# Second normalization split between GpSimd and VectorE in a fused embedding, attention and feed-forward kernel

## The chip, the cores and the metric

The kernel runs on one core of a Trainium2 chip. A core has five engines that run their own instruction streams and meet at semaphores: TensorE (PE; its weight loads are listed as PEld), VectorE (DVE), ScalarE (ACT), GpSimd (POOL) and SyncE (SP), which here issues the DMAs. The metric is the device time of one execution in microseconds (us), the median of several runs.

## The reference

64 images of 3 x 224 x 224 pixels and 64 texts of 32 tokens x 256 go through an embedding and one transformer layer; the result is 64 x 228 x 256, in float32.

```python
patches = 196 patches of 16 x 16 x 3 = 768 numbers, for each image
h = patches @ W_embed + b_embed + pos_embed          # 196 rows of 256
h = concatenate([h, txt], axis=1)                     # 228 rows
h = h + attention(layernorm(h))                       # 16 heads of 16, causal; @ Wo.T + bo
h = h + ffn(layernorm(h))                             # 256 -> 1024 -> gelu -> 256
# layernorm: (x - mean) / sqrt(var + 1e-5)
# ffn: both weight matrices made ternary (-1, 0, 1); each linear layer first divides
#      its input row by (rms(row) + 1e-8)
```

For the second normalization and the RMS division of the first feed-forward layer this gives one scale for each row: 1 / (sqrt(var) + sqrt((var + 1e-5) * 1e-16)), and one bias, -mean * scale.

## The kernel before

**Work.** The images are taken in 32 pairs. The 228 rows of an image stand as two blocks of 114, so that the small statistics of a pair are 114 x 4 numbers (two blocks of two images). The loop runs over 33 steps t; in step t pair t is embedded, normalized and multiplied into queries and keys, the maxima of the scores of pair t-1 are found, the attention of pair t-2 is done, and pair t-3 gets the output projection, the second normalization and the feed-forward layers. An ending follows, in which the last two pairs, P = 30 and L = 31, are finished with nothing of a later pair beside them.

**Order.** Each step has six rounds, k = 0 to 5. Each engine has a function `step` that calls what it has to do in each round, in an order written out by hand; nothing is reordered later. `A`, `Bm`, `Cc` and `Dd` say that pairs t, t-1, t-2 and t-3 exist. Every engine runs its instructions in that order, so that one that waits holds all behind it.

**Scores.** The four banks of `score` hold one unit of work at a time, and two kinds alternate: in each round TensorE writes the rows' scores of pair t-1 (`scores_rows`, read by VectorE's maxima, lines 979 to 984) and then the columns' scores of pair t-2 (`scores_columns`, read by ScalarE's exponential, line 677). So the columns of a round wait for VectorE's maxima of that round, and the next round's rows wait for the exponential. In the listings `score<-km,qm` are rows and `score<-qm,km` are columns. GpSimd zeroes what the causal mask excludes in the exponential's result (`causal`, line 1209), and TensorE multiplies that with the values (`pvps<-pr,vp`).

**Second normalization of pair t-3.** In round 0 TensorE makes the output projection, and VectorE adds the residual, takes the moments and writes three vectors `ve2`: the variance, (var + 1e-5) * 1e-16, and -mean (`second_moments`, lines 1136 to 1138). GpSimd, behind the mask of round 0, takes two square roots as powers (line 1234, 114 x 8), adds them (1236), takes the reciprocal as a power of -1 (1238) and multiplies for the bias `nb2` (1240); that is `scale_of`. ScalarE waits for `nb2` at the head of round 1 and writes the normalized rows `xn` (line 726, four instructions); behind them it has a copy of `pvps` (746) and round 1's exponential (677). TensorE transposes `xn` at the end of round 1 (`dense<-ident,xn`, line 366), and round 2 begins with rows' scores, followed by the feed-forward's first layer (`dense<-xT_hi,wup`).

**First normalization of pair t.** It has the same shape: GpSimd takes one power (line 1261, 114 x 4) in round 3, and VectorE makes the bias `nb1` from it (`bias_of`, line 1020), ahead of round 4's maxima.

**Pixels.** Float32 products are made from a high part and a low part. For the pixels of pair t+1, ScalarE writes the high parts of both halves (line 653) in round 3; the low parts, input minus high, are made in round 4: half 0 by VectorE (`pixels_lo`, line 927), half 1 by GpSimd behind the addition of `bo` to the rows (lines 1271, 1217). SyncE loads the next pixels into a half when its low part is done.

**Ending.** VectorE's list has, for pair P: the second moments, then `collect(L, 0)`, which waits for DMAs that repack the attention's output (lines 937 and 940), then the low parts of the transposed rows. GpSimd's `scale_of(P)` stands between two masks.

Of the kernel before, what the change touches and what calls it, by code (L numbers as in the profile page):

```python
# [6 lines left out]
ALU = mybir.AluOpType  # L7
# [56 lines left out]
def build(nc, x, txt, w_embed, b_embed, pos, wqkvo, bo, w_upT, w_downT, out):  # L64
    with ExitStack() as ctx:
# [3 lines left out]
        def sem(name):  # L69
# [25 lines left out]
        exps = sb("exps", [R, 4, 4], F32)  # L95
# [21 lines left out]
        ve2 = sb("ve2", [R, 3, 4], F32)  # L117
        pw2 = sb("pw2", [R, 3, 4], F32)
# [38 lines left out]
                                        "mv2", "x2t", "gl", "ss", "fin", "w", "we", "wa", "tsum", "tbound", "tbelow", "tern"]}  # L157

        p = {n: sem("p_" + n) for n in ["mask", "bo", "rstd1", "pw2", "nb2", "acc", "ss", "w"]}
# [486 lines left out]
        def _(eng):  # L646
# [112 lines left out]
            def step(t, hs):  # L759
# [3 lines left out]
                for k in range(ROUNDS):  # L763
# [3 lines left out]
                    if Dd and k == 1:  # L767
                        if began(t - 4):
                            eng.wait_ge(pe["x2t"], count(2, t - 4, 2))
                        eng.wait_ge(pe["xt"], count(2, t - 1, 2))  # L770
                        normalized(h[0:R, (hs + 1) % 4], xn, sc2[:], nb2, a["xn2"], p["nb2"], t - 3)
# [51 lines left out]
            def ending():  # L823
# [6 lines left out]
                normalized(h[0:R, P % 4], xn, sc2[:], nb2, a["xn2"], p["nb2"], P)  # L830
# [16 lines left out]
                normalized(h[0:R, L % 4], xn, sc2[:], nb2, a["xn2"], p["nb2"], L)  # L847
# [15 lines left out]
        def _(eng):  # L863
# [3 lines left out]
            for i, e in enumerate((-0.5, 0.5, 0.5, -1.0)):  # L867
                eng.memset(exps[:, i], e)
# [176 lines left out]
            def step(t, hs):  # L1045
                u = hs % 2
                A, Bm, Cc, Dd = live(t), live(t - 1), live(t - 2), live(t - 3)
                for k in range(ROUNDS):
                    if Bm and k == 1:
                        maxima_unit(t - 1, k, (0,))  # L1050
# [13 lines left out]
                    if Bm:  # L1064
                        maxima_unit(t - 1, k, (1,) if k == 1 else (0, 1))
# [50 lines left out]
                    if Dd and k == 4:  # L1116
                        final(t - 3, (hs + 1) % 4, 0)
                    if A and k == 5:
# [8 lines left out]
            def second_moments(pair):  # L1127
# [5 lines left out]
                if began(pair - 1):  # L1133
                    eng.wait_ge(p["nb2"], count(1, pair - 1, 1))
                mean, var = [mv2[:, :, i:i + 1].rearrange("p j o -> p (j o)") for i in range(2)]
                nc.vector.tensor_copy(ve2[:, 0], var)
                ts(ve2[:, 1], var, EPS, RMS_EPS * RMS_EPS, ALU.add, ALU.mult)
                ts(ve2[:, 2], mean, -1.0, None, ALU.mult).then_inc(v["ve2"], 1)
# [7 lines left out]
            def ending():  # L1146
                maxima_in_queries(L, L % 2, 1)
                second_moments(P)
                collect(L, 0)
                lo_part("x2t", 0, xT2[0], xT2[1], P)  # L1150
# [12 lines left out]
                gelu_lo(P, 7)  # L1163
                lo_part("x2t", 0, xT2[0], xT2[1], L)
# [23 lines left out]
        def _(eng):  # L1188
# [23 lines left out]
            def pixels_lo(pair):  # L1212

                eng.wait_ge(p["bo"], count(4, pair - 1, 4))
                apart(eng)
                eng.wait_ge(a["pix"], count(2, pair, 2))
                tt(pT[1][:, 1], xin[:, 1], pT[0][:, 1].bitcast(F32), ALU.subtract).then_inc(s_low[1], 1)
                eng.wait_ge(s_low[1], count(1, pair, 1))

# [9 lines left out]
            def scale_of(pair):  # L1229

                eng.wait_ge(v["ve2"], count(1, pair, 1))
                if began(pair - 1):
                    eng.wait_ge(a["xn2"], count(4, pair - 1, 4))
                tt(pw2[:, 0:2], ve2[:, 0:2], exps[:, 1:3], ALU.pow).then_inc(p["pw2"], 1)  # L1234
                eng.wait_ge(p["pw2"], count(3, pair, 1))
                tt(pw2[:, 2], pw2[:, 0], pw2[:, 1], ALU.add).then_inc(p["pw2"], 1)
                eng.wait_ge(p["pw2"], count(3, pair, 2))
                tt(sc2[:], pw2[:, 2], exps[:, 3], ALU.pow).then_inc(p["pw2"], 1)  # L1238
                eng.wait_ge(p["pw2"], count(3, pair, 3))
                tt(nb2[:], ve2[:, 2], sc2[:], ALU.mult).then_inc(p["nb2"], 1)  # L1240
# [7 lines left out]
            def step(t, hs):  # L1248
                A, Dd = live(t), live(t - 3)
                for k in range(ROUNDS):  # L1250
# [6 lines left out]
                    if A and k == 3:  # L1257
# [3 lines left out]
                        tt(rstd1[:], ve1[:], exps[:, 0], ALU.pow).then_inc(p["rstd1"], 1)  # L1261
                    pair, gi = columns_of(t, k)
# [76 lines left out]
```

## Time and profile before

| what | value |
|---|---|
| median of 3 runs | 1902.83 us (1902.46 to 1904.61) |
| the profiled execution's own time | 1904.38 us |
| its span in the trace | 1902.7 us |
| VectorE busy | 1378.3 us (72%) |
| ScalarE busy | 1191.4 us (63%) |
| GpSimd busy | 896.5 us (47%) |
| chain of work that ended last | PE 75%, ACT 9%, POOL 7% |
| one step of the steady part | 56.65 us (rows of round 2 start at 823.81, the step after at 880.46) |

Busy times are sums over the whole span; an engine can be busy for long and still be the one that is waited for. The chain is followed back from the last instruction, at each step to what released it. "Idle before" is the time in which an engine did nothing just before an instruction, with the instruction that let it go on.

### The profile page before, as it was taken

The page shows a single profiled execution, that of the slowest core. Times are in us where ns is not written, and L with a number is a line of the kernel's source. Part 1 is how long each engine was busy: PE and PEld are TensorE (multiplying, and loading weights), DVE is VectorE, ACT ScalarE, POOL GpSimd, SP SyncE. Part 2 cuts the span into 40 slices and gives each one's busy share as a digit, 9 for nine tenths or more (in the row PEclk, how much of TensorE's full clock was granted, in tenths as well). Part 3 has the DMA queues.
Part 4 walks back from the last instruction along what each step waited for, and adds up shares of the span by engine and source line. Part 5 has one row for each costly group of instructions (what it writes and reads, how often), then busy time and mean ns, then how long its engine had stood idle before and what let it go on. Part 6 is the DMA issues. An engine that isn't in the chain of part 4 may idle for free.

```text
span 1902.7 us, 54960 instructions
## 1 busy us (share of the span) xinstructions
PE 1793.1 (94%) x23170; PEld 1485.8 (78%) x23170; DVE 1378.3 (72%) x2242; ACT 1191.4 (63%) x1728; POOL 896.5 (47%) x776
## 2 busy tenths in 40 slices
PE   5789999999999999999999999999999999999886
PEld 5678777788787788787788877778877778878665
DVE  5678777678777778777777777777877767877645
ACT  3456666666766666766656767666666666666543
POOL 2234544454545455545445454445454445454424
PEclk8899999999999999999999999999999999999888
DMA  4111111111101111101111101111111111100010
GB/s 172 33 43 50 32 33 50 53 51 50 39 27 50 51 53 50 48 17 49 50 53 50 49 19 47 49 53 50 49 31 35 49 53 50 50 25 15 22 30 24
DMA packets 64941, 85.96 MB, mean 45 GB/s; under 512 B 14306, under 2 KB 55750, under 8 KB 64440
## 3 DMA queue, kind: packets, MB, share of 16 engines
q1 hardware_dynamic: 64696, 82.44, 14.0%
q8 instruction: 184, 3.01, 0.7%
q14 instruction: 61, 0.50, 0.1%
HBM read 45.03 MB, written 14.94 MB: 32 GB/s over the span
## 4 chain that ended last, share of the span: by engine, by line
PE 75%; ACT 9%; POOL 7%; issue 4%; DVE 2%; DMA 1%; SPq 1%; ACTq 0%; POOLq 0%; DVEq 0%
PE dense L318 45%; PE score L318 20%; PE pvps L318 6%; ACT pr L677 6%; POOL pw L1234 2%; ACT xn L726 2%; POOL pr L1209 2%; PE dense L355 2%; POOL sc L1238 2%; PE dense L538 1%; PE dense L366 1%; ACT cxraw L746 1%; DMA h<-txt 1%; POOL acc L1227 0%; SPq L284 0%
## 5 line engine op out<-in xcount | busy, mean ns | idle before, releaser
L1209 POOL TENSOR_SCALAR_AFFINE_SELECT pr<-pr 114x1368 f32<-114x1368 f32 x190 | 248.9, 1310 | 585.2 <-ACT pr L677 585.1
L677 ACT ACTIVATE pr<-score 114x1824 f32<-114x1824 f32 x190 | 320.8, 1688 | 61.0 <-PE score L318 60.7
L979 DVE TENSOR_REDUCE mx<-score 114x4 f32<-114x912 f32 x192 | 211.8, 1103 | 100.1 <-PE score L318 100.0
L1227 POOL TENSOR_TENSOR acc<-acc,sq 128x456 f32<-128x456 f32 x190 | 241.2, 1269 | 23.1 <-POOL acc L1227 0.4
L951 DVE TENSOR_TENSOR gl<-g 128x456 f16<-128x456 f32 x256 | 226.5, 931 | 19.6 <-ACT g L686 15.8
L318 PE MATMUL score<-km,qm 32*114 32x228 f32 (+1 forms) x4096 | 202.7, 323 | 39.5 <-ACT pr L677 39.5
L318 PE MATMUL dense<-wdn,g 128*114 128x256 bf16 x992 | 228.4, 278 | 1.5 <-ACT g L686 1.1
L318 PE MATMUL dense<-wdn,gl 128*114 128x256 bf16 x992 | 223.2, 273 | 0.0
L318 PE MATMUL score<-qm,km 32*114 32x228 f32 (+1 forms) x4096 | 203.1, 323 | 16.1 <-DVE mx L981 8.1
L318 PEld LDWEIGHTS score<-km,qm 32*114 32x114 f32 x4096 | 157.1, 174 | 77.6 <-issue 61.9
L746 ACT ACTIVATE cxraw<-pvps 128x456 f32<-128x456 f32 x128 | 69.7, 545 | 230.2 <-PE pvps L318 230.2
L318 PEld LDWEIGHTS score<-qm,km 32*114 32x114 f32 x4096 | 156.3, 174 | 60.5 <-issue 51.5
L318 PE MATMUL pvps<-pr,vp 114*32 114x228 f32 x4048 | 174.8, 313 | 0.9 <-POOL pr L1209 0.5
L931 DVE TENSOR_TENSOR xT_lo<-dense,xT_hi 128x456 f16<-128x456 f32 x64 | 37.5, 627 | 179.6 <-ACT xT_hi L657 179.6
L686 ACT ACTIVATE g<-dense 128x456 f32<-128x456 f32 x256 | 141.3, 552 | 26.9 <-PE dense L318 26.6
L318 PEld LDWEIGHTS pvps<-pr,vp 114*32 114x32 f32 x4048 | 110.6, 109 | 56.5 <-issue 14.2
L726 ACT ACTIVATE xn<-h,nb,sc 114x256 f32<-114x256 f32 x128 | 66.6, 590 | 137.4 <-POOL nb L1240 137.4
L318 PE MATMUL dense<-pT_hi,we_hi 128*128 128x392 f32 x384 | 141.5, 368 | 9.9 <-DVE we_lo L888 9.9
L318 PE MATMUL dense<-xT_hi,wup 128*128 128x456 f16 x512 | 142.6, 361 | 3.3 <-DVE xT_lo L931 3.2
L694 ACT ACTIVATE sq<-g 128x456 f32<-128x456 f32 x256 | 141.9, 581 | 3.2 <-POOL acc L1227 3.2
L318 PE MATMUL dense<-xT_lo,wup 128*128 128x456 f16 x512 | 142.0, 360 | 0.0
L984 DVE TENSOR_REDUCE mx<-score 114x8 f32<-114x912 f32 x128 | 140.6, 1098 | 0.0
(136 smaller groups left out, 4249.6 us busy)
## 6 DMA issues: line engine op xcount, KB each, us to landing
xin<-x SPq DMA_DIRECT2D x64, 588.0 KB, 5.0
cxraw<-cxraw SPq DMA_DIRECT2D x512, 28.5 KB, 1.8
out<-h SPq DMA_DIRECT2D x64, 228.0 KB
rs<-cxraw SPq DMA_DIRECT2D x256, 28.5 KB, 1.8
h<-txt SPq DMA_DIRECT2D x32, 64.0 KB, 3.4
km<-wqkvo SPq DMA_DIRECT2D x1, 1024.0 KB, 11.0
h<-w_upT SPq DMA_DIRECT2D x1, 1024.0 KB, 11.7
km<-w_embed SPq DMA_DIRECT2D x1, 768.0 KB, 5.3
```

The source lines that it names most:

```text
L318: return nc.tensor.matmul(*args, **kw)
L355: last = nc.tensor.transpose(ps[0:w, b * D + m * 128:b * D + m * 128 + 128], hT[:, m, c0:c0 + w], ident[:])
L677: act(probs(pair, q), score[0:R, :, 0:4 * R], ACT.Exp, scale=float(HD) ** -0.5).then_inc(a["exp"], 1)
L686: act(g[:, m], bank_of("up", m)[:, 0:T2], ACT.Gelu).then_inc(a["gelu"], 1)
L694: act(sq[:, m % 4], g[:, m], ACT.Square).then_inc(a["sq"], 1)
L726: act(dst[:, j * D:j * D + D], src[:, j * D:j * D + D], ACT.Identity, bias=bias[:, j:j + 1], scale=scale[:, j:j + 1]).then_inc(s_out_, 1)
L746: act(raw[:, k % 2].rearrange("p y s -> p (y s)"), pvps[:, 0:T2], ACT.Copy).then_inc(a["raw"], 1)
L951: tt(gl[:, m], g[:, m], hi_view(g[:, m]), ALU.subtract).then_inc(v["gl"], 1)
L979: nc.vector.tensor_reduce(mx[:, m, 1, x:128:32], score[0:R, :, 0:2 * R], AX.X, ALU.max)
L984: nc.vector.tensor_reduce(mx[:, third // 2, 0].rearrange("p (i y d) -> p i y d", i=4, y=2)[:, :, :, 0], score[0:R, :, 2 * R:4 * R].rearran ...
L1209: nc.gpsimd.affine_select(out=blocks, in_=blocks, compare_op=ALU.is_ge, fill=0.0, base=0, pattern=[[0, 4], [0, n], [1, R]], channel_multip ...
L1227: tt(acc[:], sq[:, 0] if m == 1 else acc[:], sq[:, m % 4], ALU.add).then_inc(p["acc"], 1)
```

## The change

The second normalization's two powers (now line 1240) move ahead of round 0's mask on GpSimd and become the only part of it there. The sum, the reciprocal (now a reciprocal instruction, not a power) and the bias (from the mean itself) go to VectorE, in a new `scale_of` that stands at the head of round 1, ahead of that round's maxima. ScalarE waits for VectorE's semaphore in place of GpSimd's. VectorE no longer writes -mean in `second_moments`. In the ending, `scale_of(P)` stands on VectorE behind `collect(L, 0)`, and `scale_of(L)` behind the last two low parts of pair P's gelu. The low part of pixel half 1 moves from GpSimd to VectorE, behind the first `final` of round 4. The splitting of round 1's maxima into two calls had no instruction between them and goes without effect on the order.

```diff
...
-        ve2 = sb("ve2", [R, 3, 4], F32)
-        pw2 = sb("pw2", [R, 3, 4], F32)
+        ve2 = sb("ve2", [R, 2, 4], F32)
+        pw2 = sb("pw2", [R, 2, 4], F32)
+        den2 = sb("den2", [R, 4], F32)
...
-                        normalized(h[0:R, (hs + 1) % 4], xn, sc2[:], nb2, a["xn2"], p["nb2"], t - 3)
+                        normalized(h[0:R, (hs + 1) % 4], xn, sc2[:], nb2, a["xn2"], v["nb2"], t - 3)
...
-            for i, e in enumerate((-0.5, 0.5, 0.5, -1.0)):
+            for i, e in enumerate((-0.5, 0.5, 0.5)):
...
                 for k in range(ROUNDS):
-                    if Bm and k == 1:
-                        maxima_unit(t - 1, k, (0,))
+                    if Dd and k == 1:
+                        scale_of(t - 3)
...
                     if Bm:
-                        maxima_unit(t - 1, k, (1,) if k == 1 else (0, 1))
+                        maxima_unit(t - 1, k)
...
                     if Dd and k == 4:
                         final(t - 3, (hs + 1) % 4, 0)
+                    if A and t + 1 < NPAIR and k == 4:
+                        pixels_lo(t + 1, 1)
...
                 eng.wait_ge(v["mv2"], count(4, pair, 4))
                 if began(pair - 1):
-                    eng.wait_ge(p["nb2"], count(1, pair - 1, 1))
-                mean, var = [mv2[:, :, i:i + 1].rearrange("p j o -> p (j o)") for i in range(2)]
+                    eng.wait_ge(p["pw2"], count(1, pair - 1, 1))
+                var = mv2[:, :, 1:2].rearrange("p j o -> p (j o)")
                 nc.vector.tensor_copy(ve2[:, 0], var)
-                ts(ve2[:, 1], var, EPS, RMS_EPS * RMS_EPS, ALU.add, ALU.mult)
-                ts(ve2[:, 2], mean, -1.0, None, ALU.mult).then_inc(v["ve2"], 1)
+                ts(ve2[:, 1], var, EPS, RMS_EPS * RMS_EPS, ALU.add, ALU.mult).then_inc(v["ve2"], 1)
+
+            def scale_of(pair):
+
+                eng.wait_ge(p["pw2"], count(1, pair, 1))
+                tt(den2[:], pw2[:, 0], pw2[:, 1], ALU.add).then_inc(v["den2"], 1)
+                eng.wait_ge(v["den2"], count(1, pair, 1))
+                if began(pair - 1):
+                    eng.wait_ge(a["xn2"], count(4, pair - 1, 4))
+                nc.vector.reciprocal(sc2[:], den2[:]).then_inc(v["sc2"], 1)
+                eng.wait_ge(v["sc2"], count(1, pair, 1))
+                bias_of(mv2, sc2[:], nb2, v["nb2"])
...
                 second_moments(P)
                 collect(L, 0)
+                scale_of(P)
                 lo_part("x2t", 0, xT2[0], xT2[1], P)
...
@@ -1161,6 +1175,7 @@
                 second_moments(L)
                 gelu_lo(P, 6)
                 gelu_lo(P, 7)
+                scale_of(L)
...
-            def pixels_lo(pair):
-
-                eng.wait_ge(p["bo"], count(4, pair - 1, 4))
-                apart(eng)
-                eng.wait_ge(a["pix"], count(2, pair, 2))
-                tt(pT[1][:, 1], xin[:, 1], pT[0][:, 1].bitcast(F32), ALU.subtract).then_inc(s_low[1], 1)
-                eng.wait_ge(s_low[1], count(1, pair, 1))
...
-            def scale_of(pair):
-
+            def variance_powers(pair):
                 eng.wait_ge(v["ve2"], count(1, pair, 1))
                 if began(pair - 1):
-                    eng.wait_ge(a["xn2"], count(4, pair - 1, 4))
-                tt(pw2[:, 0:2], ve2[:, 0:2], exps[:, 1:3], ALU.pow).then_inc(p["pw2"], 1)
-                eng.wait_ge(p["pw2"], count(3, pair, 1))
-                tt(pw2[:, 2], pw2[:, 0], pw2[:, 1], ALU.add).then_inc(p["pw2"], 1)
-                eng.wait_ge(p["pw2"], count(3, pair, 2))
-                tt(sc2[:], pw2[:, 2], exps[:, 3], ALU.pow).then_inc(p["pw2"], 1)
-                eng.wait_ge(p["pw2"], count(3, pair, 3))
-                tt(nb2[:], ve2[:, 2], sc2[:], ALU.mult).then_inc(p["nb2"], 1)
+                    eng.wait_ge(v["den2"], count(1, pair - 1, 1))
+                tt(pw2[:], ve2[:], exps[:, 1:3], ALU.pow).then_inc(p["pw2"], 1)
...
+                    if Dd and k == 0:
+                        variance_powers(t - 3)
                     pair, gi = columns_of(t, k)
                     if live(pair):
                         causal(pair, gi)
-                    if Dd and k == 0:
-                        scale_of(t - 3)
...
                                ALU.add).then_inc(p["bo"], 1)
-                    if A and t + 1 < NPAIR and k == 4:
-                        pixels_lo(t + 1)
...
             def ending():
                 causal(L, 2)
-                scale_of(P)
+                variance_powers(P)
                 causal(L, 3)
                 causal(L, 4)
                 causal(L, 5)
                 for m in range(1, 4):
                     accumulate(P, m)
-                scale_of(L)
+                variance_powers(L)
                 for m in range(4, 8):
...
```

`bias_of(mv, rstd, nb, semaphore)` is unchanged: one VectorE instruction, (mean * -1) * rstd.

GpSimd, from round 0 of a steady step on. Before (`pr` the masks, `pw`, `sc`, `nb` the second normalization):

```order
L1209 AFFINE_SELECT pr<-pr 114x4x342 [waits a_exp]
L1234 TENSOR_TENSOR pw<-ve,exps 114x8 [waits a_xn2,v_ve2]
L1236 TENSOR_TENSOR pw<-pw 114x4 [waits p_pw2]
L1238 TENSOR_TENSOR sc<-pw,exps 114x4 [waits p_pw2]
L1240 TENSOR_TENSOR nb<-ve,sc 114x4 [waits p_pw2]
L1209 AFFINE_SELECT pr<-pr 114x4x342 [waits a_exp]
```

and after:

```order
L1240 TENSOR_TENSOR pw<-ve,exps 114x8 [waits v_den2,v_ve2]
L1224 AFFINE_SELECT pr<-pr 114x4x342 [waits a_exp] x2
L1234 TENSOR_TENSOR acc<-sq 128x456 [waits pe_ss,a_sq]
L1234 TENSOR_TENSOR acc<-acc,sq 128x456 [waits p_acc,a_sq] x2
L1224 AFFINE_SELECT pr<-pr 114x8x114 [waits a_exp]
```

The power stands ahead of the first mask, and three instructions are gone; the two masks now follow each other, with nothing of the normalization between them.

VectorE, from the end of round 0 to round 1's maxima of a steady step (`mx`). Before:

```order
L1136 COPY ve<-mv 114x4 [waits p_nb2,v_mv2]
L1137 TENSOR_SCALAR ve<-mv 114x4
L1138 TENSOR_SCALAR ve<-mv 114x4
L979 TENSOR_REDUCE mx<-score 114x4 [waits pe_s]
L981 TENSOR_REDUCE mx<-score 114x4
```

and after:

```order
L1139 COPY ve<-mv 114x4 [waits p_pw2,v_mv2]
L1140 TENSOR_SCALAR ve<-mv 114x4
L1145 TENSOR_TENSOR den<-pw 114x4 [waits p_pw2]
L1149 RECIPROCAL sc<-den 114x4 [waits a_xn2,v_den2]
L1021 SCALAR_TENSOR_TENSOR nb<-mv,sc 114x4 [waits v_sc2]
L980 TENSOR_REDUCE mx<-score 114x4 [waits pe_s]
L982 TENSOR_REDUCE mx<-score 114x4
```

Three instructions that depend on one another, the first on GpSimd's power, now stand between the moments and the maxima.

VectorE in the ending, from the moments of pair P to the low parts of its transposed rows (`xT_lo`); `rs` and `cxraw` are `collect(L, 0)`. Before:

```order
L1136 COPY ve<-mv 114x4 [waits p_nb2,v_mv2]
L1137 TENSOR_SCALAR ve<-mv 114x4
L1138 TENSOR_SCALAR ve<-mv 114x4
L937 RECIPROCAL rs<-rs 128x228 [waits s_cx1,s_cx0]
L940 TENSOR_TENSOR cxraw<-cxraw,rs 128x2x228 [waits v_rs]
L931 TENSOR_TENSOR xT_lo<-dense,xT_hi 128x456 [waits a_x2t] x2
L945 TENSOR_TENSOR ct_lo<-cxraw,ct_hi 128x2x228 [waits a_ct]
```

and after:

```order
L1139 COPY ve<-mv 114x4 [waits p_pw2,v_mv2]
L1140 TENSOR_SCALAR ve<-mv 114x4
L938 RECIPROCAL rs<-rs 128x228 [waits s_cx1,s_cx0]
L941 TENSOR_TENSOR cxraw<-cxraw,rs 128x2x228 [waits v_rs]
L1145 TENSOR_TENSOR den<-pw 114x4 [waits p_pw2]
L1149 RECIPROCAL sc<-den 114x4 [waits a_xn2,v_den2]
L1021 SCALAR_TENSOR_TENSOR nb<-mv,sc 114x4 [waits v_sc2]
L932 TENSOR_TENSOR xT_lo<-dense,xT_hi 128x456 [waits a_x2t] x2
```

What makes pair P's scale stands behind the two instructions that wait for the DMAs.

## Rows read from the trace of the kernel before

**Rows 1.** the page's first part: busy time, share of the span, instructions
```profile
PE 1793.1 (94%) x23170; PEld 1485.8 (78%) x23170; DVE 1378.3 (72%) x2242; ACT 1191.4 (63%) x1728; POOL 896.5 (47%) x776
```

**Rows 2.** waits of 130 to 1740 us: total us, times, longest
```profile
PE score L318 <- ACT pr L677: 31.8, 29, 1.1
PE dense L366 <- ACT xn L726: 6.2, 29, 0.5
```

**Rows 3.** TensorE in order of time: start, us, [idle before <- releaser]
```profile
817.87 1.37 PE L318 MATMUL pvps<-pr,vp 114*32 114x228 f32 x32
...
819.17 1.05 PE L318 MATMUL score<-qm,km 32*114 32x228 f32 x24
...
821.72 1.00 PE L366 MATMUL dense<-ident,xn 114*128 114x114 f32 x8 [0.21 <-ACT xn L726]
...
823.81 1.05 PE L318 MATMUL score<-km,qm 32*114 32x228 f32 x24 [1.09 <-ACT pr L677]
```

**Rows 4.** GpSimd in order of time, around the second normalization
```profile
814.79 1.42 POOL L1209 TENSOR_SCALAR_AFFINE_SELECT pr<-pr 114x1368 f32<-114x1368 f32 x1 [8.35 <-ACT pr L677]
...
816.17 1.65 POOL L1234 TENSOR_TENSOR pw<-ve,exps 114x8 f32<-114x8 f32 x1
...
819.27 0.20 POOL L1240 TENSOR_TENSOR nb<-ve,sc 114x4 f32<-114x4 f32 x1
```

**Rows 5.** VectorE in order of time, same stretch
```profile
814.21 0.16 DVE L1138 TENSOR_SCALAR ve<-mv 114x4 f32<-114x4 f32 x1
...
816.73 1.11 DVE L979 TENSOR_REDUCE mx<-score 114x4 f32<-114x912 f32 x1 [2.36 <-PE score L318]
...
817.75 1.10 DVE L981 TENSOR_REDUCE mx<-score 114x4 f32<-114x912 f32 x1
```

**Rows 6.** ScalarE in order of time, same stretch
```profile
819.58 2.08 ACT L726 ACTIVATE xn<-h,nb,sc 114x256 f32<-114x256 f32 x4 [4.44 <-POOL nb L1240]
...
822.00 1.67 ACT L677 ACTIVATE pr<-score 114x1824 f32<-114x1824 f32 x1
```

**Rows 7.** first normalization of the same step, GpSimd and VectorE
```profile
844.01 1.02 POOL L1261 TENSOR_TENSOR rstd<-ve,exps 114x4 f32<-114x4 f32 x1 [1.83 <-DVE ve L1108]
844.65 0.63 DVE L945 TENSOR_TENSOR ct_lo<-cxraw,ct_hi 128x456 fp32r<-128x456 f32 x1 [0.72 <-ACT ct_hi L735]
845.00 1.57 POOL L1209 TENSOR_SCALAR_AFFINE_SELECT pr<-pr 114x1368 f32<-114x1368 f32 x1
845.21 1.37 DVE L1020 SCALAR_TENSOR_TENSOR nb<-mv,rstd 114x4 f32<-114x4 f32 x1
```

**Rows 8.** line 1020: durations in ns, min/median/max, first and last start
```profile
L1020 DVE SCALAR_TENSOR_TENSOR nb<-mv,rstd x32: 150/1369/1372, 27.0 to 1751.9; 114x4 f32<-114x4 f32 x32
```

**Rows 9.** small dependent operations on VectorE, in order of time
```profile
851.14 0.18 DVE L1029 RECIPROCAL ssq<-ssq 114x4 f32<-114x4 f32 x1
...
851.36 0.48 DVE L1039 SCALAR_TENSOR_TENSOR h<-dense,ssq,h 114x256 f32<-114x256 f32 x1
```

**Rows 10.** VectorE in the pixel part of a step
```profile
848.60 1.37 DVE L927 TENSOR_TENSOR pT_lo<-xin,pT_hi 128x1176 fp32r<-128x1176 f32 x1
...
854.03 0.48 DVE L1039 SCALAR_TENSOR_TENSOR h<-dense,ssq,h 114x256 f32<-114x256 f32 x1 [1.80 <-PE dense L318]
```

**Rows 11.** last pairs: VectorE, then TensorE, in order of time
```profile
1844.18 1.58 DVE L937 RECIPROCAL rs<-rs 128x228 f32<-128x228 f32 x1 [10.09 <-DMA cxraw<-cxraw]
...
1845.79 0.63 DVE L940 TENSOR_TENSOR cxraw<-cxraw,rs 128x456 f32<-128x456 f32 x1
...
1841.79 1.78 PE L366 MATMUL dense<-ident,xn 114*128 114x114 f32 x8 [0.91 <-ACT xn L726]
...
1848.26 0.56 PE L318 MATMUL dense<-xT_hi,wup 128*128 128x456 f16 x1 [2.25 <-DVE xT_lo L931]
```

**Rows 12.** first step: VectorE, then TensorE
```profile
31.91 0.62 DVE L931 TENSOR_TENSOR aT_lo<-dense,aT_hi 128x456 fp32r<-128x456 f32 x1
...
32.63 0.72 PE L318 MATMUL dense<-aT_hi,wa_hi 128*128 128x456 f32 x1 [1.54 <-DVE aT_lo L931]
```

More of the change, by code:

```diff
@@ L94, in build @@
         ve1 = sb("ve1", [R, 4], F32)
-        exps = sb("exps", [R, 4, 4], F32)
+        exps = sb("exps", [R, 3, 4], F32)
         aT = [sb("aT_hi", [128, 2, T2], F32R), sb("aT_lo", [128, 2, T2], F32R)]
@@ L156, in build @@
                                         "max", "mq", "rs", "ones", "ct", "h2", "st2",
-                                        "mv2", "x2t", "gl", "ss", "fin", "w", "we", "wa", "tsum", "tbound", "tbelow", "tern"]}
-        p = {n: sem("p_" + n) for n in ["mask", "bo", "rstd1", "pw2", "nb2", "acc", "ss", "w"]}
+                                        "mv2", "den2", "sc2", "nb2", "x2t", "gl", "ss", "fin", "w", "we", "wa", "tsum", "tbound", "tbelow", "tern"]}
+        p = {n: sem("p_" + n) for n in ["mask", "bo", "rstd1", "pw2", "acc", "ss", "w"]}
         def began(pair):
@@ L829, in ending @@
                 eng.wait_ge(pe["x2t"], count(2, P - 1, 2))
-                normalized(h[0:R, P % 4], xn, sc2[:], nb2, a["xn2"], p["nb2"], P)
+                normalized(h[0:R, P % 4], xn, sc2[:], nb2, a["xn2"], v["nb2"], P)
                 exponential(L, 5)
@@ L846, in ending @@
                 eng.wait_ge(pe["x2t"], count(2, P, 2))
-                normalized(h[0:R, L % 4], xn, sc2[:], nb2, a["xn2"], p["nb2"], L)
+                normalized(h[0:R, L % 4], xn, sc2[:], nb2, a["xn2"], v["nb2"], L)
                 eng.wait_ge(pe["up"], count(8, P, 8))
```

## The prediction

> **What bounds the kernel now.** I read the page first: TensorE is busy for 94% of the span, VectorE for 72%, ScalarE for 63% and GpSimd for 47% [rows 1]. So what is saved on an engine is worth something only where TensorE waits for it. I asked next for the waits of the steady part. TensorE has two of them, each 29 times: 31.8 us in all for ScalarE's exponential and 6.2 us for the normalized rows `xn`, together 38.0 / 29 = 1.31 us a step [rows 2]. In order of time both lie at one place: the transposes of `xn` wait 0.21 us, and the rows' scores behind them, at 823.81, wait 1.09 us for the exponential [rows 3]. Then I followed back who makes them late. ScalarE begins `xn` at 819.58, after 4.44 us of idling for `nb2`, is busy with it for 2.08 us, and does the exponential behind it, from 822.00 to 823.67 [rows 6]. GpSimd makes `nb2` from 816.17 to 819.47, behind its mask of 814.79 to 816.21, although VectorE's vectors were there at 814.37 [rows 4, 5]. So the second normalization is on the path of every step, with 3.3 us of GpSimd time, and 1.31 us a step is the most that its shortening can give: TensorE has no other waits there to give back.
>
> **The second normalization in a step.** The power goes ahead of the mask and starts when VectorE is done, which writes one vector fewer: at about 814.4 instead of 816.17. It takes 1.65 us as before and ends at 816.03 [rows 4]. Its mask comes behind it, 816.0 to 817.45, where it ended at 816.21. TensorE wants that mask at 817.87 [rows 3], so the later mask is covered, with 0.4 us left.
>
> The sum, the reciprocal and the bias are new on VectorE. Small dependent operations there follow each other after 0.22 us, and a small one takes 0.15 to 0.18 us [rows 8, 9]. Left alone they would end at 816.1 + 0.6 = 816.7, just when the round's maxima begin (816.73) [rows 5]. But GpSimd's mask runs at that time. Rows 7 show the same arrangement in the first normalization: a power, a mask right behind it, and VectorE's bias, which reads two vectors from SBUF. The bias started at 845.21 and took 1.37 us; it ended at 846.58, the mask at 846.57. Alone it takes 0.15 us (the shortest of 32; the median is 1.369) [rows 8]. The power held nothing up: the low part at 844.65 took its 0.63 us inside it. The mask itself took 1.57 us where the free one takes 1.42, because that low part was ahead of it [rows 4, 7]. So of a mask and a VectorE instruction with two SBUF inputs the second to come waits for the whole of the first. The mask is ready when the power ends; the sum comes some 0.1 us later, since it needs the power's semaphore. I take the sum to be held to 817.45. Reciprocal and bias add 0.22 + 0.19: `nb2` is ready at 817.86. From both sides: 816.7 if nothing is held, and 819.1 if sum and bias were each held for 1.37 us; I stay at the row that has the same three instructions.
>
> The Trainium skill (SBUF — State Buffer, section "Who interferes with whom") says the same against this change: a VectorE instruction with two inputs in SBUF contends with a GpSimd instruction that reads SBUF, and whichever issues first keeps the shared port to its end while the other blocks fully. The trace agrees, with 1.37 us in place of 0.15. With the rule each step gives 0.48 us, without it 1.31, as worked out from rows below.
>
> What is queued behind the held sum: the two maxima of round 1, 816.73 to 818.85, i.e. 2.12 us [rows 5]. They would start at about 817.8 and end at 819.92. For them waits TensorE with the columns' scores, which share the banks; it starts about 0.1 us after VectorE's end (31.91 + 0.62 to 32.63) [rows 12]. So the columns' scores start at 820.0 instead of 819.17: a new wait of 0.83 us at a place that had none [rows 3]. TensorE then goes on as before: from the columns' start to the transposes is 821.72 - 0.21 - 819.17 = 2.34 us, the transposes take 1.0, and the rows' scores could start at 823.3. Is ScalarE in time? `xn` from 817.96 to 820.04, ahead of the transposes at 822.3; the exponential, which needs the columns (820.0 + 1.05, and 0.1 more), from 821.15 to 822.8, ready at 822.95. Yes, with 0.4 us left. Both old waits go and the new one comes: 1.31 - 0.83 = 0.48 us gained in a step. There are 29 such steps and one more, t = 32, of the same shape: 30 x 0.48 = 14.4 us.
>
> **The pixel half.** GpSimd loses an instruction that stands off the path, which gives nothing by itself: TensorE's only waits in the steady part are the two of rows 2. VectorE gets one of 1.37 us [rows 10], behind the first `final` of round 4. There it has idled 1.80 us, until 854.03, for TensorE [rows 10]: 852.23 + 1.37 = 853.6, covered with 0.4 us left. Held by a GpSimd instruction for the 1.4 us of a mask, it would end at 855.0 and push the second `final` by 1.0 us, and what stands behind that, the low parts of the first normalization; I take 0, since the mask of that round comes only when its exponential has ended. SyncE may load the second half earlier, which TensorE's waits don't ask for. In the first step there is no `final` and no such idle time: the instruction stands ahead of `aT_lo`, for which TensorE waited (1.54 us) [rows 12]. I charge the whole 1.4 us there, between 0 and 2.
>
> **The ending.** VectorE's list puts pair P's scale behind `collect(L, 0)`, which waits 10.09 us for DMAs and ends at 1845.79 + 0.63 = 1846.42 [rows 11]. With 0.6 us for the three small ones `nb2` is there at 1847.0, and `xn`, 2.07 us, lasts to 1849.2. TensorE had begun its transposes at 1841.79; now 1849.3, 7.5 us later. Before, it waited 2.25 us more ahead of the first feed-forward product at 1848.26 [rows 11], and that wait is overtaken. So 7.5 - 2.25 = 5.2 us are lost. Queued behind the waiting `xn` on ScalarE is the last exponential, and the copies for the feed-forward layer behind it. From below the cost is 0 (all of it absorbed by later waits), from above 7.5. Pair L's scale has the accumulations of GpSimd beside it and may be 0.5 us later; I charge nothing for that.
>
> **The sum.** -14.4 + 1.4 + 5.2 = -7.8 us. The profiled execution took 1904.4 us, so it would take 1896.6; the median of the runs shown, 1902.8, lies 1.6 us below it, so the median after is 1895.0, 0.4% faster. What a measurement of this kernel can tell from no change is about 0.2%, 3.8 us.
>
> **The rivals.**
> Nothing is held. For it: the power's row shows that a GpSimd instruction need not hold VectorE. Against it: rows 8, where 1.37 is the median. All 1.31 us come back: 39.3 - 6.6 = 32.7 us, 1870.
> The sum slips in. Should the mask take the port 0.2 us or more after its recorded start, sum and reciprocal pass, and only the bias is held, to 817.45. The maxima then start at 817.4, the new wait is 0.43 us, and a step gives 0.88: 26.4 - 6.6 = 19.8 us, 1883. Against it: rows 7, where the bias came 0.21 us behind the mask and was held, though the mask had a wait of its own there.
> Slower: VectorE's head of round 1 holds the maxima longer. The place is the same, and it decides from a new wait of 1.09 us on: then a step gives only 0.22, which the first step and the ending eat up (6.6 / 30). At the upper bound of 819.1 for `nb2` the columns start at 821.3, the new wait is 2.1 us, each step loses 0.8, and the kernel takes 1902.8 + 24 + 6.6 = 1933; with the wait at 1.31 it takes 1909. For it: two of the three instructions read two vectors. Against it: behind the mask GpSimd's next instruction waits for the exponential, so nothing is there to hold the bias a second time.
> No difference: steps as forecast, but the ending costs 11 us or more, since TensorE comes out of a longer idle time there and its transposes already run at the lower of its levels (1.78 us for eight, where the steady ones take 1.00) [rows 3, 11]: 1900 to 1903.
>
> **Chances.** The forecast has 60%, with its own range of 1889 to 1901; of that, 50 points lie below 1899.0 and 10 within 0.2%. The sum slips in: 13%. Nothing is held: 8%. No difference by the ending: 8%. Slower: 11%. That makes faster 0.71, same 0.18, slower 0.11. The range of 1877 to 1904 leaves out the case without a hold and most of the slower one.
>
> **What the profile after would show.** The sum on VectorE at 1.3 to 1.5 us, its end with the mask's; reciprocal and bias at 0.2. The power starting 0.1 us behind VectorE's second vector. No wait of TensorE for `xn`, none or under 0.1 us for the exponential at round 2, and a new one of some 0.8 us for the maxima (the second `mx` of round 1). A step of 56.2 us where it was 56.65. VectorE's idle time before the second `final` down from 1.80 to about 0.4. In the ending `xn` at about 1847 less what the steps gained, TensorE idle for more than 8 us before the transposes. The forecast is wrong if the sum takes 0.2 us, if the mask's `pvps` products wait, or if the new wait is over 1.1 us.

## The result, and the profile after

The changed kernel takes 1883.16 us (median of 4 runs, 1882.52 to 1887.14) beside 1903.72 us for the kernel before on the same chip; the ratio is 0.9894, with a 95% interval of 0.9876 to 0.9913. The profiled execution took 1882.52 us, 21.9 us less than that of before. The prediction was 1895.0, a gain of 7.8 us: the sign was right, and the size by far too small: the measured time lies below the forecast's own 1889 to 1901. The measured time is the one that the rival "the sum slips in" gave (1883), and yet that rival is wrong: the sum did not slip in, as the rows show.

The page of the changed kernel, its first part and its TensorE clock in 40 slices (the row of before for the first line is in [rows 1]):

```profile
PE 1778.9 (95%) x23170; PEld 1483.5 (79%) x23170; DVE 1467.2 (78%) x2336; ACT 1195.8 (64%) x1728; POOL 768.6 (41%) x649
PEclk8999999999999999999999999999999999999988
```

VectorE is busy for 89 us more and GpSimd for 128 us less, and neither number says where the 20 us came from. TensorE's waits in the steady part do (total us, times, longest):

```profile
PE score L319 <- DVE mx L982: 22.6, 29, 1.0
```

The two waits of [rows 2] are gone, and the forecast new one stands in their place, for the maxima of round 1: 22.6 / 29 = 0.78 us. This is VectorE around it, in order of time:

```profile
804.05 0.17 DVE L1140 TENSOR_SCALAR ve<-mv 114x4 f32<-114x4 f32 x1
805.99 1.36 DVE L1145 TENSOR_TENSOR den<-pw 114x4 f32<-114x4 f32 x1 [1.77 <-POOL pw L1240]
807.38 0.18 DVE L1149 RECIPROCAL sc<-den 114x4 f32<-114x4 f32 x1
807.60 0.16 DVE L1021 SCALAR_TENSOR_TENSOR nb<-mv,sc 114x4 f32<-114x4 f32 x1
807.68 1.10 DVE L980 TENSOR_REDUCE mx<-score 114x4 f32<-114x912 f32 x1
808.69 1.10 DVE L982 TENSOR_REDUCE mx<-score 114x4 f32<-114x912 f32 x1
```

GpSimd:

```profile
804.30 1.65 POOL L1240 TENSOR_TENSOR pw<-ve,exps 114x8 f32<-114x8 f32 x1 [7.94 <-DVE ve L1140]
805.92 1.42 POOL L1224 TENSOR_SCALAR_AFFINE_SELECT pr<-pr 114x1368 f32<-114x1368 f32 x1
```

and TensorE:

```profile
807.82 1.37 PE L319 MATMUL pvps<-pr,vp 114*32 114x228 f32 x32
809.94 1.05 PE L319 MATMUL score<-qm,km 32*114 32x228 f32 x24 [0.75 <-DVE mx L982]
...
811.93 0.34 PE L319 MATMUL dense<-pT_lo,we_hi 128*128 128x392 f32 x1
812.11 0.94 PE L367 MATMUL dense<-ident,xn 114*128 114x114 f32 x8
```

The sum of four numbers a row takes 1.36 us and ends at 807.35, where the mask ends at 807.34: it is held, as forecast. Reciprocal and bias follow in 0.4 us, the maxima behind them end at 809.79, and TensorE goes on at 809.94. The mask starts 1.90 us ahead of the products that want it, where it was 3.08 us, so it is 1.2 us later in its step, as forecast; it still ends ahead of them (807.82, no wait). A step now lasts 55.89 us (first feed-forward product of step 3 at 143.79 and of step 31 at 1708.68, divided by 28), where it lasted 56.65: 0.77 us less, not 0.48.

TensorE's instructions are the same in both traces, so they can be matched one by one to see where the traces part. The lead of the changed kernel is 0.85 us at the end of step 2, 23.18 after step 31, 26.92 after step 32, and 21.85 at the end. These leads are between two single executions. Against the terms of the prediction:

| stretch | forecast | measured | missed |
|---|---|---|---|
| start, steps 0 to 2 | +1.4 | -0.85 | -2.3 |
| steps 3 to 31, 29 of them | -13.9 | -22.3 | -8.4 |
| step 32 | -0.5 | -3.7 | -3.3 |
| ending | +5.2 | +5.1 | -0.1 |
| sum | -7.8 | -21.9 | -14.1 |

### The profile page after: what moved, and what is told of

The parts are those of the page before. It is cut to its first block, busy times and chain, and to the rows that moved or that the text cites. A ratio compares the mean times of both kernels' runs of the same rounds, so it can differ in the third digit from the quotient of the medians.

```text
span 1880.8 us, 54927 instructions
## 1 busy us (share of the span) xinstructions
PE 1778.9 (95%) x23170; PEld 1483.5 (79%) x23170; DVE 1467.2 (78%) x2336; ACT 1195.8 (64%) x1728; POOL 768.6 (41%) x649
## 4 chain that ended last, share of the span: by engine, by line
PE 73%; DVE 17%; issue 3%; POOL 3%; DMA 1%; ACT 1%; SPq 1%; POOLq 0%; DVEq 0%; ACTq 0%
PE dense L319 43%; PE score L319 20%; PE pvps L319 4%; POOL pw L1240 3%; PE dense L367 3%; DVE st L965 2%; DVE den L1145 2%; DVE mx L980 2%; DVE mx L985 2%; DVE qm L994 2%; DVE h L961 2%; DVE mx L982 2%; PE dense L356 2%; PE dense L539 2%; DVE mv L969 1%
## 5 line engine op out<-in xcount | busy, mean ns | idle before, releaser
L687 ACT ACTIVATE g<-dense 128x456 f32<-128x456 f32 x256 | 141.5, 553 | 22.6 <-PE dense L319 22.3
L1240 POOL TENSOR_TENSOR pw<-ve,exps 114x8 f32<-114x8 f32 x32 | 53.0, 1657 | 239.8 <-DVE ve L1140 239.8
L319 PEld LDWEIGHTS dense<-wdn,g 128*114 128x114 bf16 x992 | 131.0, 132 | 9.6 <-ACT g L687 1.5
```

Source lines behind the costliest of these rows:

```text
L319: return nc.tensor.matmul(*args, **kw)
L687: act(g[:, m], bank_of("up", m)[:, 0:T2], ACT.Gelu).then_inc(a["gelu"], 1)
L1240: tt(pw2[:], ve2[:], exps[:, 1:3], ALU.pow).then_inc(p["pw2"], 1)
```

## The experiments

Each run had executions of the kernel before on the same chip; ratios are to those. "Step" is worked out as above from each trace.

**e1 and e2: the two halves of the change.** e1 is the changed kernel with the pixel half left on GpSimd; e2 is the kernel before with the pixel half alone moved. e1's edit of the changed kernel (GpSimd's own `pixels_lo` comes back with it):

```diff
                         final(t - 3, (hs + 1) % 4, 0)
-                    if A and t + 1 < NPAIR and k == 4:
-                        pixels_lo(t + 1, 1)
...
                                ALU.add).then_inc(p["bo"], 1)
+                    if A and t + 1 < NPAIR and k == 4:
+                        pixels_lo(t + 1)
```

> The change with the low part of pixel half 1 left on GpSimd. Theory 1 (the second normalization alone makes the gain of a step): the distance from one step's transposes of xn to the next is 55.88 us as in the changed kernel, the sum is held to 1.36 us, and the time is 1881 to 1885 us. Rival (the pixel half taken off GpSimd brings the part of the gain that the forecast lacked, 0.29 us a step): the step is 56.17 us and the time 1890 to 1893 us.

> The kernel before with nothing but the low part of pixel half 1 moved to VectorE. Theory 1: the step stays at 56.65 us, VectorE's idle time before the second final falls from 1.80 to about 0.4 us, the start is up to 2 us later, and the time is 1902 to 1906 us. Rival (the pixel half brings 0.29 us a step): 56.36 us and 1894 to 1897 us.

e1: 1884.27 us, ratio 0.9908 (0.9891 to 0.9924), step 55.88. e2: 1904.19 us, ratio 1.0004 (0.9994 to 1.0014), step 56.65. The second normalization makes the whole gain that the timing can see and the pixel half none, as theory 1 had it. Its cover in the steps is what the prediction read: VectorE's idle time before the second `final` is 0.51 us in e2, where it was 1.80 [rows 10] (e2, VectorE):

```profile
854.43 1.37 DVE L927 TENSOR_TENSOR pT_lo<-xin,pT_hi 128x1176 fp32r<-128x1176 f32 x1
856.32 0.88 DVE L1039 SCALAR_TENSOR_TENSOR h<-dense,ssq,h 114x256 f32<-114x256 f32 x2 [0.51 <-PE dense L318]
```

**e3 and e7: is the sum held by GpSimd's mask?** In e3 the sum is a reduction over one operand and the bias four instructions that read one vector and a scalar; in e7 only the sum is changed:

```diff
-                tt(den2[:], pw2[:, 0], pw2[:, 1], ALU.add).then_inc(v["den2"], 1)
+                nc.vector.tensor_reduce(den2[:], pw2[:].rearrange("p i j -> p j i"), AX.X,
+                                        ALU.add).then_inc(v["den2"], 1)
...
-                bias_of(mv2, sc2[:], nb2, v["nb2"])
+                for j in range(4):
+                    last = ts(nb2[:, j:j + 1], mv2[:, j, 0:1], sc2[:, j:j + 1], -1.0, ALU.mult, ALU.mult)
+                last.then_inc(v["nb2"], 1)
```

> The changed kernel with the sum as a reduction over one operand and the bias as four instructions with one SBUF operand and a scalar from another, so that none reads two vectors from SBUF. Theory 1 (GpSimd's mask holds the sum, and that makes TensorE's new wait for the maxima): the reduction takes about 0.2 us although the mask runs, nb2 is ready some 0.7 us earlier, the new wait falls from 0.77 us to 0.1 or less, the step is 55.05 to 55.15 us and the time 1857 to 1862 us. Rival (it is the place on VectorE that costs, not the port: anything that waits for the power ahead of the maxima makes them late): the step stays above 55.6 us and the time above 1875 us.

> The changed kernel with the sum alone as a reduction over one operand; the bias still reads two vectors from SBUF. Theory 1 (the mask holds each VectorE instruction with two SBUF operands to its end): the reduction takes about 0.2 us, the bias is held instead and ends with the mask, 0.4 us sooner than now; the new wait falls from 0.77 to about 0.37 us, the step is 55.48 us and the time 1869 to 1873 us. Rival (only the first instruction behind the power is slow, whatever it reads): the step stays at 55.88 us.

e3: 1859.76 us, ratio 0.9777 (0.9763 to 0.9792), step 55.11. Its trace, GpSimd's mask first, then VectorE:

```profile
741.91 1.42 POOL L1227 TENSOR_SCALAR_AFFINE_SELECT pr<-pr 114x1368 f32<-114x1368 f32 x1
```
```profile
741.99 0.17 DVE L1145 TENSOR_REDUCE den<-pw 114x4 f32<-114x8 f32 x1 [1.76 <-POOL pw L1243]
742.19 0.18 DVE L1150 RECIPROCAL sc<-den 114x4 f32<-114x4 f32 x1
742.40 0.58 DVE L1153 TENSOR_SCALAR nb<-mv,sc 114x1 f32<-114x1 f32 x4
742.89 1.10 DVE L980 TENSOR_REDUCE mx<-score 114x4 f32<-114x912 f32 x1
```

The same mask runs, and none of the six is held; 0.9 us after the power the maxima begin. TensorE has no wait left in the steady part. e7: 1873.98 us, ratio 0.9844 (0.9828 to 0.9860), step 55.48, all three as theory 1 gave them or within 1 us. Its sum and bias over all pairs (ns, min/median/max), and TensorE's wait:

```profile
L1145 DVE TENSOR_REDUCE den<-pw x32: 155/163/165, 135.4 to 1836.0; 114x4 f32<-114x8 f32 x32
L1021 DVE SCALAR_TENSOR_TENSOR nb<-mv,sc x32: 164/950/954, 135.8 to 1836.4; 114x4 f32<-114x4 f32 x32
PE score L319 <- DVE mx L982: 10.8, 29, 0.6
```

The sum is free and the bias takes the hold, 0.95 us, since it comes 0.4 us later into the mask. So what decides beside this mask is whether the instruction reads two vectors from SBUF, and both rivals fall: the place in VectorE's list is the same in e3, and in e7 the instruction that is held is no longer the first behind the power.

**e8: is it the early power or the move to VectorE?** GpSimd's mask of round 0 stands ahead of the power again:

```diff
-                    if Dd and k == 0:
-                        variance_powers(t - 3)
                     pair, gi = columns_of(t, k)
                     if live(pair):
                         causal(pair, gi)
+                    if Dd and k == 0:
+                        variance_powers(t - 3)
```

> The changed kernel with GpSimd's power behind the mask of round 0 again; sum, reciprocal and bias stay on VectorE and nothing on GpSimd runs beside them. Theory 1: the power ends 1.8 us later, the three small ones take 0.6 us unheld, nb2 is 0.7 us later than in the changed kernel, the new wait for the maxima is 1.45 to 1.5 us, the step is 56.5 to 56.6 us and the time 1900 to 1905 us: the early power is then the whole gain. Rival (the move to VectorE gives most of it, since the reciprocal as a power is gone): the step is 56.1 us or less and the time below 1890 us.

1903.24 us, ratio 0.9998 (0.9989 to 1.0008), step 56.47 (0.03 below the range expected). Nothing is held there in the steps, and `nb2` is sooner than in the kernel before; yet the maxima behind it wait, and TensorE waits 38.4 / 28 = 1.37 us for them:

```profile
PE score L319 <- DVE mx L982: 38.4, 28, 1.6
```

Moving the small operations to VectorE is worth 0.18 us a step without the power's new place and nothing in the whole time, since the last stretch, from step 32's first feed-forward product, takes 116.2 us for 113.1; with it the kernel is 18 us faster on the same chip (e9). The reverse, the early power with the small operations left on GpSimd, was not run, so that the early power alone makes the gain is not shown.

**e6: what is a wait of TensorE worth?** The steps had given 0.77 us where the recorded waits, 1.31 - 0.83, promised 0.48. In the kernel before, both waits are taken away and nothing else is changed: in the steps ScalarE waits for the moments alone and takes a constant for scale and bias, which leaves the second normalization's scaling out of the output.

```diff
...
-                        normalized(h[0:R, (hs + 1) % 4], xn, sc2[:], nb2, a["xn2"], p["nb2"], t - 3)
+                        eng.wait_ge(v["mv2"], count(4, t - 3, 4))
+                        normalized(h[0:R, (hs + 1) % 4], xn, exps[:, 0], exps[:, 0], a["xn2"], None, t - 3)
```

> The kernel before, with the second normalization's scale and bias made as before but not used in the steps: ScalarE waits for the moments alone and takes a constant for both, so that it starts xn some 5 us earlier (the output is not the reference's in that part). Both waits of TensorE then go and nothing else changes. Theory 1 (a wait costs TensorE more than its recorded idle time, since a matmul that need not wait starts before the one ahead of it is recorded as ended): the step falls by 1.60 us to 55.03 to 55.07 us, the time is 1854 to 1858 us. Rival (a wait costs its recorded idle time, 1.31 us for the two together): 55.34 us and 1862 to 1866 us.

1852.16 us, ratio 0.9733 (0.9717 to 0.9749), step 55.04: 1.61 us less than 56.65, as theory 1 said, and not 1.31. (The whole time is 1.8 us below the 1854 to 1858 expected.) The rows of before show where the other 0.3 us were. Its last embedding products ahead of the transposes' wait in [rows 3] (0.21 us) are

```profile
820.98 0.34 PE L318 MATMUL dense<-pT_hi,we_lo 128*128 128x392 f32 x1
821.16 0.34 PE L318 MATMUL dense<-pT_lo,we_hi 128*128 128x392 f32 x1
```

They start 0.18 us apart and last 0.34 each: the next one starts before the one ahead has ended. So without a wait the transposes would start at 821.34; they start at 821.72. The wait cost 0.38 us, and the recorded idle time, counted from the modelled end at 821.50, is 0.21. In the changed kernel the distance is 0.18 us indeed (811.93 to 812.11, above). For the second wait, from the start of the transposes to that of the rows' scores, it is 2.09 us in [rows 3] and 0.87 in the changed kernel (812.11 to 812.98): 1.22 us for a recorded 1.09. Together 1.60. The new wait has no such part. It lies behind the `pvps` products, which have 32 columns of weights; that this is the reason was not tested. It is 0.78 recorded, and 55.89 - 55.11 = 0.78 between the changed kernel and e3; in e7 0.37 recorded and 55.48 - 55.11 = 0.37.

The Trainium skill (Trainium Kernel Development and Optimization, section "Performance Expectations") warns that matmul busy time is a bad metric for how close a kernel is to the best possible, because matmuls are pipelined. The rows above agree: 0.34 us is recorded for each product that starts 0.18 us after the one ahead. In this case the idle time between the records misleads as well, 0.21 us for a wait that cost 0.38.

**e4: the ending.** Pair P's scale ahead of `collect(L, 0)`:

```diff
                 second_moments(P)
-                collect(L, 0)
                 scale_of(P)
+                collect(L, 0)
```

> The changed kernel with pair P's scale ahead of collect(L, 0) on VectorE in the ending. Theory 1 (the scale stands behind a wait for DMAs and costs 5.0 us there): the transposes of pair P start some 7 us sooner, the first feed-forward product of the ending 5 us sooner, and the time is 1877 to 1879 us. Rival (later waits of the ending take most of it back): a gain of 0 to 2 us, 1881 to 1883 us.

1881.82 us, ratio 0.9889 (0.9874 to 0.9904), in the range of the rival and not in that of theory 1; the timing can't tell it from the changed kernel. In the traces the stretch from step 32's first feed-forward product to the end is 116.3 us in the changed kernel and 113.4 in e4, between the two theories. The changed kernel's ending, VectorE and then TensorE, as forecast from [rows 11]:

```profile
1818.13 0.63 DVE L941 TENSOR_TENSOR cxraw<-cxraw,rs 128x456 f32<-128x456 f32 x1
1818.68 0.16 DVE L1145 TENSOR_TENSOR den<-pw 114x4 f32<-114x4 f32 x1
...
1821.47 1.78 PE L367 MATMUL dense<-ident,xn 114*128 114x114 f32 x8 [7.91 <-ACT xn L727]
...
1825.62 0.92 PE L319 MATMUL dense<-xT_hi,wup 128*128 128x456 f16 x2
```

and e4's, TensorE:

```profile
1817.29 1.78 PE L367 MATMUL dense<-ident,xn 114*128 114x114 f32 x8 [0.37 <-ACT xn L727]
...
1823.65 0.94 PE L319 MATMUL dense<-xT_hi,wup 128*128 128x456 f16 x2 [2.15 <-DVE xT_lo L932]
1824.39 0.97 PE L319 MATMUL dense<-xT_lo,wup 128*128 128x456 f16 x2
```

e4's trace is some 3.2 us behind the changed kernel's before these transposes, by what differed at the start and in TensorE's clock, and 4.2 ahead at them: 7.3 us won. 2.2 are given back at once to the wait for the low parts, which need the same `collect`, and 2.3 more in products at the lower clock (0.97 us for two, where the steady ones take 0.55) up to the end of the next weighted values (`pvps`); some 1.5 come back further on, where the changed kernel waits longer.

**e9 and e10: the two kernels once more.**

> The changed kernel once more, for what differs between two executions of it. Theory 1 (the 2.2 us at the start and some 3 us of the 3.7 us in step t = 32, by which the changed kernel was ahead, are TensorE's clock level in that execution and not the change): the step is 55.88 us again, but one of the two stretches is 1 us or more longer or shorter than in the first execution. Rival (the change brings them): both stretches are the same to 0.2 us.

> The kernel before once more, for what differs between two executions. Theory 1 (what the changed kernel was ahead by in step t = 32 is the shorter idle time of TensorE before the feed-forward products, which then run at the higher level): the step is 56.65 us and the 32 products of step 32 last 7 us or more again, where they last 6.33 us in every changed kernel. Rival (it is chance of the execution): they may last 6.33 us here too.

e10 took 1902.46 us (one execution). e9 took 1884.93 us (ratio 0.9906, 0.9889 to 0.9923), and its first feed-forward product is at 143.80, the first one's at 143.79: the rival of e9, that both stretches are the same, was met. But e4, whose instructions are the same up to the ending, has it at 145.86, and the kernel before at 145.54 in one execution and, in e10, at 143.72. So executions of one kernel differ by about 2 us in the first three steps, and the 2.3 us missed there are of that size; they are not shown to be the change's. Against e10's trace the changed kernel is 1.0 us later at the end of step 2, not 0.85 us earlier, for a forecast +1.4; the whole span is then 19.9 us shorter and not 21.85. What the change does there is visible nevertheless. TensorE's first products with `aT_hi` waited 1.54 us in [rows 12]; in the changed kernel VectorE has (VectorE, then TensorE)

```profile
30.53 3.42 DVE L928 TENSOR_TENSOR pT_lo<-xin,pT_hi 128x1176 fp32r<-128x1176 f32 x2
33.88 1.16 DVE L932 TENSOR_TENSOR aT_lo<-dense,aT_hi 128x456 fp32r<-128x456 f32 x2
```
```profile
34.60 0.72 PE L319 MATMUL dense<-aT_hi,wa_hi 128*128 128x456 f32 x1 [3.37 <-DVE aT_lo L932]
```

1.8 us later, and not 1.4: two low parts take 3.42 us, not 2 x 1.37. GpSimd's four additions run beside them and take 5.06 us where they took 3.92; that the two slow each other was not tested.

Step 32 is another matter. Here is a stretch with its 32 feed-forward products: in the kernel before, in e10, and in the changed kernel (the fields behind the busy times are the granted clock, the DMA share and GB/s):

```profile
1789.50:1798.00 8.50, 8.50 (x48) 3.90 (x45) 6.21 (x8) 4.98 (x11) 1.16 (x2) 0.78 0.01 4
```
```profile
1788.00:1796.00 8.00, 8.00 (x47) 3.58 (x39) 5.93 (x8) 4.69 (x10) 1.02 (x1) 0.79 0.02 4
```
```profile
1764.00:1771.00 7.00, 7.00 (x60) 3.73 (x58) 6.44 (x10) 6.08 (x12) 1.73 (x2) 1.00 0.04 11
```

Both executions of the kernel before run part of them at the lower level: from first to last start it is 7.77 and 7.51 us, as theory 1 of e10 had it, and 6.88 in e2. The ten other traces, all those with the new normalization and e6, have 5.98 and a granted clock at the full level. TensorE's waits ahead of them, in the kernel before and then in the changed one:

```profile
1785.02 1.00 PE L366 MATMUL dense<-ident,xn 114*128 114x114 f32 x8 [2.28 <-ACT xn L726]
1787.11 1.89 PE L318 MATMUL score<-km,qm 32*114 32x228 f32 x24 [1.10 <-ACT pr L677]
...
1789.60 0.94 PE L318 MATMUL dense<-xT_hi,wup 128*128 128x456 f16 x2
```
```profile
1757.58 1.37 PE L319 MATMUL pvps<-pr,vp 114*32 114x228 f32 x32 [1.42 <-POOL pr L1224]
1760.13 1.05 PE L319 MATMUL score<-qm,km 32*114 32x228 f32 x24 [1.18 <-DVE mx L982]
...
1763.14 1.05 PE L319 MATMUL score<-km,qm 32*114 32x228 f32 x24 [1.02 <-ACT pr L678]
...
1764.46 0.56 PE L319 MATMUL dense<-xT_hi,wup 128*128 128x456 f16 x2
```

From the start of the rows' scores to the first of the 32 products it is 2.49 us in the kernel before and 1.32 in the changed one, the same instructions with no wait: 1.17 us by the clock level, and 1.79 more in the 32 products. So 2.96 of the 3.74 us of this step are the level. The idle time gave 0.78, about as in a steady step: the wait for `xn` was 2.28 us and is gone, but the later mask, covered in the steady step, is not covered here, and its products wait 1.42 us where they waited 0.21.

The level fell in the three traces that have the old wait for `xn`, and in none of the ten others; whether by the wait is not shown. e8's TensorE idled about as much in this step (2.97 and 1.02 us, where before has 0.74, 2.28 and 1.10), and its level stayed. TensorE, and then the stretch with the 32 products:

```profile
1779.72 1.05 PE L319 MATMUL score<-qm,km 32*114 32x228 f32 x24 [2.97 <-DVE mx L982]
```
```profile
1784.00:1790.50 6.50, 6.50 (x47) 3.24 (x40) 5.93 (x9) 5.58 (x12) 1.31 (x2) 1.00 0.02 7
```

**e5 and e11: all that helped.** e5 is e3 with e4's order in the ending; e11 is e5 with the pixel half left on GpSimd.

> The changed kernel with the sum as a reduction, the bias as four one-operand instructions, and pair P's scale ahead of collect(L, 0). Theory 1 (the two costs are independent): the steps give what they gave with the unheld form (55.11 us a step) and the ending what it gave with the scale moved alone (about 3 us), so 1855 to 1858 us. Rival (the ending's gain is lost again to TensorE's clock level or to the queue of repacking DMAs): 1859 to 1861 us.

> The same with the low part of pixel half 1 left on GpSimd. Theory 1 (on VectorE it costs 1.8 us in the first step and nothing in the others): 1 to 2 us faster than with it on VectorE, 1853 to 1857 us, with the same step of 55.11 us. Rival (in the faster steps GpSimd's 2.7 us of pixel work holds VectorE's two-operand instructions and costs 0.1 us a step or more): 3 us slower, 1858 to 1861 us.

e5: 1859.36 us, ratio 0.9766 (0.9753 to 0.9779), not to be told from e3: its rival, not theory 1, though the trace's last stretch is 3.9 us shorter than e3's (112.6 to 116.6). e11: 1856.28 us, ratio 0.9756 (0.9743 to 0.9769), step 55.12: 2.4% below the kernel before where the change alone gave 1.1%, and the lowest median of the complete kernels. It is in the range of its theory 1, but its interval overlaps that of e5, so the timing does not show it to be faster than e5. Its first product with `aT_hi` starts at 32.97 us, 1.6 us before the changed kernel's. It leaves out the pixel half.

## Why the prediction was wrong

**The place and the chain: right.** Both waits of TensorE go, and a new one comes at the columns' scores. The power is early (804.30, 0.08 us behind VectorE), the mask is covered, the exponential is in time, and the step's new bound is the pair of maxima behind the normalization on VectorE.

**The held sum: right.** 1.36 us with its end at the mask's, and a new wait of 0.78 us for a forecast 0.83. e3 and e7 show that it is the second SBUF operand. The time of the rival in which the sum slips in (1883) was met by chance: the sum did not slip in, and other terms made up the difference.

**The term that failed: the worth of the two old waits.** The prediction took "1.31 us a step is the most that its shortening can give" from the recorded idle times. They were worth 1.60 to 1.61 us, as e6 shows by itself. So a step gave 0.77 and not 0.48 us, and 29 steps 8.4 us more. (1.61 less the new wait of 0.78 would be 0.83; e3, with no wait left, has a step of 55.11 and e6 55.04, and these 0.06 us stay open.) The proof was in the trace of before: start-to-start distances of TensorE's products, 0.18 us beside a duration of 0.34.

**Step 32: a term was missing.** It was taken as one more step of the same shape, for 0.5 us. It gave 3.7. 0.78 of them are idle time, about as in a steady step, and that is partly chance: without embedding products the wait for `xn` was 2.28 us, and the mask's products, which the prediction had as never waiting, wait 1.42. The other 2.96 us are TensorE's clock level, which fell in the kernel before and not in the changed one. The sum had nothing for it. Why it fell stays open.

**The start: the term was too small (1.8 us for 1.4) and the execution's own variation of about 2 us hid it.** The table has -0.85 there against one execution of the kernel before; against the other, e10, it is +1.0.

**The ending: right at the place that was named, and in its sum partly by chance.** Ahead of the transposes the lead was 27.66 us, at them 20.32 (7.3 us lost for a forecast 7.5), and at the first feed-forward product 22.64 (5.0 for 5.2). Between step 32 and the transposes 0.7 us are won, and behind the product 0.8 are lost, which nearly cancel in the table. With the scale ahead of the queue the trace's last stretch is shorter by 2.9 us (e4) or 3.9 (e5 beside e3), so not all of the 5.1 is shown to be the queue's. That the cure would be worth less than the cost was not foreseen; the low parts need the same DMAs.

**The pixel half: right;** e2 shows no change in the step or the time, with the cover read as 0.4 us and measured as 0.51.

## What to carry to other kernels

Value a wait of TensorE by start-to-start distances: take the distance over the wait and subtract that of the same pair of instructions where nothing waits, or the spacing of like products; the recorded idle time was too small here behind products of 128 columns of weights. Where a small VectorE operation must run beside a GpSimd instruction that holds it, as this mask does, give it one SBUF vector (a reduction, or a vector with a scalar operand): here that was worth another 1.2%. And read first, middle and last steps separately, since a wait or a mask that is covered in the steady step may not be where the cover is missing (0.21 us and 2.28 for `xn`, none and 1.42 for the mask), and look at the granted clock there.

## What the runs showed of the hardware

- A GpSimd power does not hold VectorE for its whole time as the mask does: in [rows 7] a low part with two SBUF operands, started 0.64 us into a power of 1.02 us, took its usual 0.63 us. The mask held each such instruction to its end: 1.37 us for the first normalization's bias, 1.36 for the sum, 0.95 for a bias that came later.
- The reciprocal of 114 x 4 takes 0.18 us on VectorE; as a power of -1 on GpSimd it took 1.01 us (kernel before, ns, min/median/max):

```profile
L1238 POOL TENSOR_TENSOR sc<-pw,exps x32: 1006/1011/1014, 138.5 to 1869.9; 114x4 f32<-114x4 f32 x32
```

- The same 32 feed-forward products take 5.98 us from first to last start at the full clock and 6.9 to 7.8 where part of them runs at the lower level (1.2 of 2.4 GHz), after idle stretches of 2.3 us and 0.3 to 1.1 us. In e8 they take 5.98 us behind idle stretches of 2.97 and 1.02 us, so that idle time alone does not tell whether the level falls.
